# Scan stage: state sums as four 64x64 products, B replicated in float32 straight from the projection

## The edit

The sum of a unit is made by four products of 64 rows and 64 columns in place of two of 128 by 128; the second half of the positions is stored with its two blocks of 64 rows swapped in `y_ps`, so `z` is made and `w_out` used in that order too, which takes a third block of `w_out` and two more loads. The skip term (`d_diag`) goes the same way, in one unit of a tile in place of two. Every unit's B that TensorE makes comes from the float32 rows of the projection in `dbc`, by 16 rows of weights (rows 0 to 15 for the first half of the positions, 64 to 79 for the second). The bfloat16 tiles, the steps that made them on ScalarE and GpSimd, their transfers and their semaphores are gone. The list of GpSimd's units, the rings and the places of the front jobs are unchanged.

```diff
-B_ROWS, B_COLS = 3 * N_ST, L // 8
-HALF_ROWS = slice(0, B_ROWS), slice(64, 64 + B_ROWS)
 B_COPIES = slice(0, N_ST), slice(4 * N_ST, 5 * N_ST)
-LOADS = [2, 9, 13, 8]
+LOADS = [2, 9, 13, 10]
 
 
...
+def side(block):
+
+    return slice(E_HI * block, E_HI * block + E_HI)
...
-                 (w_out[E_HI:128, 1, :], t["W_out"][E_LO:E_IN])] + both(d_skip, "D") +
+                 (w_out[E_HI:128, 1, :], t["W_out"][E_LO:E_IN]), (w_out[0:E_HI, 2, :], t["W_out"][E_HI:E_LO]),
+                 (w_out[E_HI:128, 2, :], t["W_out"][0:E_HI])] + both(d_skip, "D") +
                 [(x1[:, b, :], t["x"][b]) for b in (2, 3)],
...
-                for b, _ in tile_seqs(tile):
-                    w = w_z[:, 0:E_LO] if kind_of(tile) == 0 else w_z[:, E_LO:E_IN]
-                    mm = pe.matmul(bank("z", g, th)[tile_rows(tile, b), :], w,
+                for block in range(2):
+                    if kind_of(tile) == 0:
+                        b, w = tile_seqs(tile)[0][0], w_z[:, side(block)]
+                    else:
+                        b, w = tile_seqs(tile)[block][0], w_z[:, E_LO:E_IN]
+                    mm = pe.matmul(bank("z", g, th)[side(block ^ th), :], w,
                                    xn[:, b, PAD + th * HALF:PAD + th * HALF + HALF], start=True, stop=True)
                 mm.then_inc(job_done, 1)
...
-                mm = pe.matmul(out[0:C, :], w_out[rows, kind_of(tile), :], y[rows, g % 3, cols(th)],
-                               start=(part == 0), stop=(part == 1))
+                if kind_of(tile) == 0:
+                    w = w_out[:, 2 * th, :]
+                else:
+                    if th == 1:
+                        rows = side(1 - b % 2)
+                    w = w_out[rows, 1, :]
+                mm = pe.matmul(out[0:C, :], w, y[rows, g % 3, cols(th)], start=(part == 0), stop=(part == 1))
...
                 tile, n = divmod(k, N_ST)
-                if k == 0:
-                    left(pe, J("xp", 0, 0, 1))
-                if k == (first_product(tile) if tile else min(set(range(EARLY_UNITS, N_ST)) - set(POOL_UNITS))):
-                    for s in tile_seqs(tile):
-                        pe.wait_ge(st_done, 32 * (SEQS.index(s) + 1))
+                if k == first_product(tile):
+                    for b, d in tile_seqs(tile):
+                        left(pe, J("xp", b, d, 1))
                 if k >= 2:
                     pe.wait_ge(scanned, k - 1)
-                if k < EARLY_UNITS:
-                    for th in range(2):
-                        rows = B_COPIES[th]
-                        mm = pe.matmul(bu[:, k % 2, cols(th)], pick_f[rows, n:n + 1].to_broadcast([N_ST, 128]),
-                                       dbc[rows, 0, cols(th)], start=True, stop=True)
-                    mm.then_inc(spread, 1)
-                    return
                 for th in range(2):
+                    copy = B_COPIES[th]
                     for b, d in tile_seqs(tile):
                         rows = tile_rows(tile, b)
                         mm = pe.matmul(bu[rows, k % 2, cols(th)],
-                                       pick[HALF_ROWS[th], n:n + 1].to_broadcast([B_ROWS, rows.stop - rows.start]),
-                                       st[HALF_ROWS[th], seq_slot(b, d), cols(th)], start=True, stop=True)
+                                       pick[copy, n:n + 1].to_broadcast([N_ST, rows.stop - rows.start]),
+                                       dbc[copy, seq_slot(b, d), cols(th)], start=True, stop=True)
                 mm.then_inc(spread, 1)
...
-                if n in (SKIP_UNIT, SKIP_UNIT + 1):
+                if n == SKIP_UNIT:
                     if tile == 0:
                         pe.wait_ge(d_spread, 2)
-                    half = cols(n - SKIP_UNIT)
-                    pe.matmul(y_ps[:, half], d_diag[:, kind_of(tile), :], xr_of(tile)[:, half], start=False, stop=False)
+                    for th in range(2):
+                        for block in range(2):
+                            rows = side(block)
+                            pe.matmul(y_ps[side(block ^ th), cols(th)], d_diag[rows, kind_of(tile), rows],
+                                      xr_of(tile)[rows, cols(th)], start=False, stop=False)
                 for th in range(2):
-                    mm = pe.matmul(y_ps[:, cols(th)], ident[:, :], hc[:, k % HC_RING, cols(th)],
-                                   start=(n == 0 and d == 0), stop=(n == N_ST - 1))
+                    for block in range(2):
+                        rows = side(block)
+                        mm = pe.matmul(y_ps[side(block ^ th), cols(th)], ident[rows, rows],
+                                       hc[rows, k % HC_RING, cols(th)], start=(n == 0 and d == 0),
+                                       stop=(n == N_ST - 1))
                     if k == UNITS - 1:
                         mm.then_inc(summed_last, 1)
...
-            pe.wait_ge(set_up, 4)
...
+                    act.wait_ge(spread, products_before(N_ST * (tile_of("H", 0, d) + 1)))
...
-            def fetch_b(b, d):
-
-                slot, i = seq_slot(b, d), SEQS.index((b, d))
-                act.wait_ge(c_stored[slot], 16 * (b // 2 + 1))
-                if i:
-                    act.wait_ge(b_low, i)
-                rows = bc_d[2 * b + d, 0:N_ST, :].rearrange("n (k c) -> (n k) c", c=B_COLS)
-                act.dma_start(b_left[:, :], rows).then_inc(b_back, 16)
-
-            def high(b, d):
-                i = SEQS.index((b, d))
-                act.wait_ge(b_back, 16 * (i + 1))
-                if i:
-                    act.wait_ge(parts_stored, 16 * i)
-                nc.scalar.activation(b_parts[:, 0, :], b_left[:, :], ACT.Copy).then_inc(b_high, 1)
-
-            def middle(b, d):
-                act.wait_ge(b_rest, SEQS.index((b, d)) + 1)
-                nc.scalar.activation(b_parts[:, 1, :], b_left[:, :], ACT.Copy).then_inc(b_mid, 1)
-
-            def store_parts(b, d):
-                i = SEQS.index((b, d))
-                act.wait_ge(b_low, i + 1)
-                act.dma_start(st_d[i].rearrange("q n (k c) -> (n k) q c", c=B_COLS), b_parts[:, :, :])\
-                    .then_inc(parts_stored, 16)
-
-            def load_parts(b, d):
-                slot, i = seq_slot(b, d), SEQS.index((b, d))
-                act.wait_ge(parts_stored, 16 * (i + 1))
-                if b >= 2:
-                    act.wait_ge(spread, products_before(N_ST * (tile_of("H", 0, d) + 1)))
-                for th, rows in enumerate(HALF_ROWS):
-                    act.dma_start(st[rows, slot, cols(th)], st_d[i][:, :, cols(th)].rearrange("q n t -> (q n) t"))\
-                        .then_inc(st_done, 16)
...
-                    if name == "xp" and job[2] == 1:
-                        for lag, step in zip(SPLIT_LAGS, (fetch_b, high, middle, store_parts, load_parts)):
-                            if done + lag == k:
-                                step(*job[0:2])
...
-            fetch_b(0, 0)
-            act.wait_ge(set_up, 5)
+            act.wait_ge(set_up, 4)
             decay(0)
-            high(0, 0)
             decay(1)
-            middle(0, 0)
             decay(2)
-            store_parts(0, 0)
             decay(3)
             for th in range(2):
                 conv_left(1, th)
             silu(1)
-            load_parts(0, 0)
...
-        def rest(i):
-            pool = nc.gpsimd
-            pool.wait_ge(b_high, i + 1)
-            pool.tensor_tensor(b_left[:, :], b_left[:, :], b_parts[:, 0, :], ALU.subtract).then_inc(b_rest, 1)
-
-        def lowest(i):
-            pool = nc.gpsimd
-            pool.wait_ge(b_mid, i + 1)
-            pool.tensor_tensor(b_parts[:, 2, :], b_left[:, :], b_parts[:, 1, :], ALU.subtract).then_inc(b_low, 1)
...
-                    if name == "xp" and job[2] == 1:
-                        if done + SPLIT_LAGS[1] == k:
-                            rest(SEQS.index(tuple(job[0:2])))
-                        if done + SPLIT_LAGS[2] == k:
-                            lowest(SEQS.index(tuple(job[0:2])))
...
-            nc.vector.tensor_copy(pick[:, :], pick_f).then_inc(set_up, 1)
...
-    return {"center": center, "ident": np.eye(128), "pick": np.tile(np.eye(64, N_ST) + np.eye(64, N_ST, -N_ST) + np.eye(64, N_ST, -2 * N_ST), (2, 1))[:64 + 3 * N_ST],
+    return {"center": center, "ident": np.eye(128), "pick": np.tile(np.eye(64, N_ST), (2, 1))[:5 * N_ST],
```

More of the change, by code:

```diff
@@ L8 @@
 F32 = mybir.dt.float32
-BF16 = mybir.dt.bfloat16
 ALU = mybir.AluOpType
@@ L101 @@
 B_RING, B_AHEAD, B_LOAD = 3, 4, 4
-SPLIT_LAGS = (2, 4, 5, 6, 8)
 def groups_of(b):
@@ L142, in tile_of, with mamba @@
     return TILE_ORDER.index((kind, i, d))
-def mamba(nc, t, x1, early, bn_stats, bc_d, st_d):
+def mamba(nc, t, x1, early, bn_stats, bc_d):
     with ExitStack() as ctx:
@@ L160, in mamba @@
         w_dt = sb("w_dt", [ROWS, E_IN])
-        w_out = sb("w_out", [128, 2, C])
+        w_out = sb("w_out", [128, 3, C])
         a_neg = sb("a_neg", [128, 2, N_ST])
@@ L167, in mamba @@
```

(14 more changed lines are left out.)

## The program it belongs to

```python
dbl = xr @ W_xproj                       # dt (6 columns), B (16), C (16)
dt = softplus(dbl[..., :6] @ W_dt + b_dt)
Bm, Cm = dbl[..., 6:22], dbl[..., 22:]
A = -exp(A_log)
def step(h, inp):
    dt_t, B_t, C_t, x_t = inp
    h = exp(dt_t[:, :, None] * A) * h + (dt_t * x_t)[:, :, None] * B_t[:, None, :]
    y_t = einsum('ben,bn->be', h, C_t)   # sum over the 16 states
    return h, y_t
y = (ys + xr * D) * silu(z)
return y @ W_out
```

## Baseline

| | |
|---|---|
| median of 3 runs | 1075.87 us |
| profiled execution: its own time / its span | 1074.05 us / 1072.0 us |
| TensorE products, busy | 986.1 us (92%) |
| TensorE weight loads, busy | 349.4 us (33%) |
| VectorE busy | 882.6 us (82%) |
| ScalarE busy | 515.1 us (48%) |
| GpSimd busy | 881.2 us (82%) |
| mean granted TensorE clock | 0.971 of full speed |

### One profiled run, no edit

The page is one execution under the profiler, slowest core; times in us unless marked ns, Lnnn a source line. Parts: engine busy times, 40 slices in busy tenths (PEclk is TensorE's granted clock), DMA queues, the critical chain, the costliest instruction groups (busy, mean ns, idle before and its releaser), DMA issues. The chain is left out here.

```text
span 1072.0 us, 9652 instructions
## 1 busy us (share of the span) xinstructions
PE 986.1 (92%) x3244; PEld 349.4 (33%) x3244; DVE 882.6 (82%) x579; ACT 515.1 (48%) x556; POOL 881.2 (82%) x375
## 2 busy tenths in 40 slices
PE   8899998999999899999998779999999999999478
PEld 3233332333333333333332223333333333333122
DVE  1489997989999999999999999600869798989982
ACT  5675846686776754766765745221203013011222
POOL 0299997989999999999999999200698999999990
PEclk8989999999999999999999999999999999999779
DMA  3466687755679767876568875258958796955103
GB/s 94 130 225 204 218 197 170 207 189 188 234 194 217 214 226 195 204 222 233 202 206 206 215 233 207 55 135 127 201 95 132 167 144 136 166 103 74 34 0 84
DMA packets 122301, 179.04 MB, mean 167 GB/s; under 512 B 68240, under 2 KB 83068, under 8 KB 122252
## 3 DMA queue, kind: packets, MB, share of 16 engines
q1 hardware_dynamic: 113420, 169.34, 62.7%
q10 hardware_dynamic: 8832, 9.09, 3.2%
HBM read 152.90 MB, written 12.02 MB: 154 GB/s over the span
## 5 line engine op out<-in xcount | busy, mean ns | idle before, releaser
L786 POOL TENSOR_TENSOR hc<-h,c_rep 128x1024 f32<-128x1024 f32 x191 | 446.3, 2361 | 20.5 <-DVE h L842 10.6
L842 DVE TENSOR_TENSOR_SCAN h<-a,bu 128x1024 f32<-128x1024 f32 x192 | 434.0, 2280 | 21.3 <-ACT bu L680 4.6
L480 PE MATMUL y_ps<-hc,ident 128*128 128x512 f32 x768 | 372.2, 610 | 4.3 <-POOL hc L786 3.1
L670 ACT ACTIVATE a<-dt,a_neg 128x1024 f32<-128x1024 f32 x192 | 217.1, 1142 | 101.0 <-DVE h L842 95.0
L480 PEld LDWEIGHTS y_ps<-hc,ident 128*128 128x128 f32 x768 | 141.4, 192 | 202.2 <-issue 180.3
L1338 POOL TENSOR_TENSOR prod_p<-vw,at 128x3584 f32<-128x3584 f32 x18 | 130.4, 7245 | 80.8 <-ACT at L1295 79.5
L829 DVE TENSOR_TENSOR bu<-bu,u 128x1024 f32<-128x1024 f32 x138 | 166.8, 1209 | 9.0 <-PE bu L448 8.9
L1185 PE MATMUL sc_ps<-x,w_up 128*64 128x480 f32 (+3 forms) x672 | 141.0, 570 | 1.0 <-DMA x<-qk 1.0
L1185 PE MATMUL sc_ps<-x,w_low 96*64 96x480 f32 (+6 forms) x672 | 136.5, 556 | 0.0
L796 POOL TENSOR_TENSOR b_rep<-b_rep,u 128x1024 f32<-128x1024 f32 x54 | 127.6, 2362 | 3.4 <-DMA b_rep<-bc_d 3.4
L1278 ACT ACTIVATE sc<-sc_ps,rel 128x512 f32<-128x512 f32 x24 | 16.5, 687 | 225.0 <-PE sc_ps L1185 225.0
(11 more groups left out here) (138 smaller groups left out, 779.3 us busy)
## 6 DMA issues: line engine op xcount, KB each, us to landing
c_rep<-bc_d SPq DMA_DIRECT2D x128, 512.0 KB, 4.3
c_rep<-bc_d SPq DMA_DIRECT2D x128, 256.0 KB, 5.2
b_rep<-bc_d SPq DMA_DIRECT2D x38, 512.0 KB, 5.8
vw<-v_d SPq DMA_DIRECT2D x24, 532.0 KB, 8.6
x<-qk SPq DMA_DIRECT2D x66, 140.0 KB, 4.4
b_rep<-bc_d SPq DMA_DIRECT2D x32, 256.0 KB, 5.6
scores_d<-sc ACTq DMA_DIRECT2D x48, 98.0 KB
at<-scores_d SPq DMA_DIRECT2D x48, 98.0 KB, 4.6
```

The source lines that it names most:

```text
L480: mm = pe.matmul(y_ps[:, cols(th)], ident[:, :], hc[:, k % HC_RING, cols(th)], start=(n == 0 and d == 0), stop=(n == N_ST - 1))
L670: nc.scalar.activation(a[:, k % A_RING, :], dt[:, tile % 2, :], ACT.Exp, scale=a_neg[:, kind_of(tile), n:n + 1]).then_inc(exp_done, 1)
L786: nc.gpsimd.tensor_tensor(hc[:, k % HC_RING, :], h[:, k % H_RING, :], c_rep[:, k % C_RING, :], ALU.mult).then_inc(hc_done, 1)
L842: nc.vector.tensor_tensor_scan(scan_order(h[:, k % H_RING, :], d), scan_order(a[:, k % A_RING, :], d), scan_order(bu[:, k % 2, :], d), 0.0 ...
```

## Measured

Change in run time: +4.3%.

| | before | after |
|---|---|---|
| median | 1075.44 us | 1120.01 us |
| span of the profiled execution | 1072.0 us | 1119.8 us |
| mean granted TensorE clock | 0.971 | 0.872 |
| half-clock time up to 760 us | 34 us | 253 us |
| TensorE products busy | 986.1 us | 1022.7 us |

The ratio of after to before is 1.0427, 95% interval 1.0397 to 1.0457: slower. One run of after took 1155.95 us, more than 3% above the others at a clock of 0.836; it is in the median and not in the ratio.

A forecast was written before the change was run, and what follows sets the result against it. VectorE and GpSimd were taken as the floor, with their waiting for TensorE and GpSimd's splitting to win. Two thirds of GpSimd's 8.4 + 5.2 = 13.6 us, 9 us, gave 1075.9 - 9 = 1067 us, range 1059 to 1075 us.

The forecast's parts named there:

- four quarter products cost 1.08 us at full clock: TensorE's new sum and new B of a unit: each four float32 products on array quarters, 1.08 us, from the dt products.
- VectorE and GpSimd are the floor: From 400 to 550 us VectorE is busy 146, GpSimd 147 of 150 us; their large instructions stay unchanged.
- B's later arrival hides: B that TensorE makes is ready 0.7 us later; mostly hidden, being asked for a scan and a multiplication ahead.
- 9 us to win from GpSimd's waits for slots and its splitting work: GpSimd's 8.4 us slot waits plus 5.2 us small subtractions, 13.6 us; two thirds taken, 9 us, for the whole span.
- TensorE's 61 us less work: Sums and B over 540 us: 367 us of TensorE work before, 306 us after, 61 us less.
- with the thinner work: TensorE's granted clock, 0.98 to 1.00, might fall; would act like the 1190 us case; slower by over 0.2% given 0.11.
- the price of 1190 us: Only pairs of 64x64 products overlap: sum 2.16 us, unit 3.9 us, TensorE the floor; slower by over 0.2% given 0.11.

## Afterwards

### Why the prediction was wrong

**What was measured.** The change took the kernel from 1075.4 to 1120.0 us (ratio 1.0427, 1.0397 to 1.0457), where 1067 us, faster, was forecast. The main cause is TensorE's granted clock together with what the new work costs at the lower level. Up to 760 us TensorE ran at half clock, 1.2 GHz, for 253 us against 34 us before. At that level the sum of a unit (TensorE adds its `hc` to `y_ps`), the B of a unit (one row replicated over 128 rows for VectorE) and one job for another tile took 1.98 + 1.98 + 2.03 us, 5.8 us from sum to sum, where a unit lasted 3.27 us before. VectorE's wait for B grew from 8.9 to 56.3 us; these 47.4 us answer to the 47.8 us between the two profiled spans. That the clock makes the loss, and that with quarter sums the rows of the B products decide the clock, was shown by changing these rows alone: with 64 rows in place of 16, the added ones with zero weights, the kernel took 1066.1 us (ratio 0.9947 to its own before) at a mean clock of 0.945 instead of 0.872. With only the storing that this needed, and B from 16 rows, it took 1117.8 us.

**Right: four quarter products cost 1.08 us at full clock.** At full clock the changed kernel took 1.09 us for the sum and 1.09 to 1.13 us for B. The Trainium skill, "TensorEngine Tiling (Array Packing)", section "Key Properties", says that such tiles work independently and in parallel. The trace agrees: four quarter products together took 1.09 us, where two whole ones of as many columns took 1.98 us before.

**Right only while the clock holds: VectorE and GpSimd are the floor, and B's later arrival hides.** With B from 64 rows VectorE was busy 517 and GpSimd 521 of the 540 us from 100 to 640 us, and VectorE waited 7.9 us for B, about as before, although a B took 1.13 us instead of 0.39. In the changed kernel both were busy only 474 of these 540 us.

**Right in kind, a little large: 9 us to win from GpSimd's waits for slots and its splitting work.** With B from 64 rows, so with the clock mostly restored, the gain was 5.3 us (1071.4 to 1066.1 us). From 60 to 720 us GpSimd's wait for free slots of `hc`, 9.7 us before, was gone there, but its wait for VectorE's scans grew from 10.6 to 19.1 us, so much of what it saved it spent waiting for them. Quarter sums alone gave 2.8 us (ratio 0.9969, 0.9944 to 0.9994).

**Wrong: the sum took TensorE's 61 us less work as pure gain at the clock of before.** The prediction read a clock of 0.98 to 1.00 and took it as given; a clock that falls "with the thinner work" was named in one clause as acting alike, without a price or a size of its own, and the price of 1190 us went to quarters that don't overlap, which did not happen. What that term was worth is the 4.8%, about 50 us, between the kernel with B from 16 rows (1.0427 of its before) and the one with B from 64 rows (0.9947). The clock of before belonged to the work of before: two 128x128 products in each unit. Each half of the change shows a part. With the quarter sums alone the clock fell too, 208 us at half, but B from bfloat16 parts took 0.6 us even at half clock, TensorE was busy only 426 of 540 us, and the kernel took 1068.6 us. With the float32 B alone and whole sums the clock was 0.977 on average, and the kernel took 1125.9 us since TensorE was full, 532 of 540 us. Together they lower the clock and leave TensorE no slack at the lower level: in the windows of 1 us at half clock from 60 to 680 us it was busy 99% of the time and VectorE 80%, with the quarter sums alone 90% and 94%.

**What the falls look like.** Before, the clock halved for 3.4 us behind a 2.87 us wait of TensorE at 171 us, and in the 8 us ahead of each of the four falls from 100 to 700 us TensorE was idle for 2.5 to 3.6 us. After, most falls came behind waits too, but not all. At 582.9 us the clock, 1.00 from 574 to 582 us, halved for 20 us although TensorE was busy 13.00 of the 13 us up to 583 us; the timeline there:

```profile
575.60 1.10 PE L358 MATMUL f_ps<-xr,w_x 64*102 64x512 f32 x2
576.63 1.09 PE L476 MATMUL y_ps<-hc,ident 64*64 64x512 f32 x8
577.54 1.04 PE L471 MATMUL y_ps<-xr,d_diag 64*64 64x512 f32 x8
578.39 1.04 PE L476 MATMUL y_ps<-hc,ident 64*64 64x512 f32 x8
579.38 1.13 PE L439 MATMUL bu<-dbc,pick 16*128 16x512 f32 x4
580.43 1.09 PE L368 MATMUL f_ps<-dbc,w_dt 6*64 6x512 f32 x8
581.45 1.09 PE L476 MATMUL y_ps<-hc,ident 64*64 64x512 f32 x8
582.47 1.73 PE L439 MATMUL bu<-dbc,pick 16*128 16x512 f32 x4
584.13 1.99 PE L476 MATMUL y_ps<-hc,ident 64*64 64x512 f32 x8
```

So the thin products lower the clock by themselves here. From about 197 us on it stayed at 0.50 for 34 us with TensorE busy all the time on quarter sums, 16-row B products and jobs for other tiles, and it rose at 231 us, behind four records of 128x128 products. Such products are not needed for a rise: at 415 us it rose in the midst of quarter sums. Adding 128x128 products of zero weights to each unit cut the half-clock time from 253 to 55 us and, against its own before, the loss from 4.3% to 2.9%, though it gave TensorE 104 us more to do; TensorE also waited less there, 14.7 against 42.7 us of 540 us. With B from 64 rows it waited more, 75.7 us, and the half-clock time fell to 82 us all the same. So how much of the array the products fill, and not only how busy TensorE is, is what these runs show to matter. Whether the added rows count by what they carry or by being addressed was not tried by itself; in the 64-row kernel 68 of the 96 added rows carried zeros against zero weights.

### What to carry to other kernels

When a change packs or thins products on an engine with a gated clock, price TensorE's work at both levels: if the sum at half clock is above the period of the other engines, the clock is part of the prediction. It need not cost anything: quarter sums alone ran 208 us at half clock and the kernel was no slower, as TensorE had slack even then. A busy TensorE is no sign of a full clock; read the granted clock beside the busy time. Where a product is thin and its length doesn't depend on its rows, rows added with zero weights are free and may hold the clock: here 64 rows in place of 16 were worth about 50 us.

### What the runs showed of the hardware that was not expected

- With TensorE busy 5.00 of 5 us and no wait the clock stayed at 0.50 for 34 us, while its products were quarter sums, 16-row B products and 96-row jobs for other tiles; at 582.9 us it fell after 13 us without a wait.
- 48 rows of zero weights added to each B product took the half-clock time from 253 to 82 us without lengthening the B of a unit (1.13 us both).
- With zero-weight products of 128x128 in each unit the clock was 0.961 on average against 0.872. TensorE also waited less there (14.7 against 42.7 us from 100 to 640 us), so how much of this the products' fill did is open; that rows with zero weights do count is shown by the 64-row B, where TensorE waited more.
- A float32 product of 256 columns between quarter products cost 0.68 us, not half of the 0.97 us that one of 512 columns took before. Its 128x128 weight load of 0.19 us and the change from quarters to the whole array may each have a share; they were not measured apart.
